# First late query group moved into the last edge turn, positive part kept in PSUM, early node statistics spread over the linear stage

### What does this kernel compute?

```python
xn = _layernorm(x)
x = x + gnn(xn, ...) + mix(xn)            # edge attention + linear attention
x = x + ffn(_layernorm(x), ...)           # slice attention

def mix(x, Wq, Wkv, Wproj, bproj):        # 8 heads of 32
    q = elu(x @ Wq.T) + 1                 # = min(exp(q), 1) + max(q, 0)
    k = elu(x @ Wk.T) + 1;  v = x @ Wv.T
    D_inv = 1 / maximum(q . k.sum(nodes), 1e-6)
    context = k.T @ v                     # per head
    return (q @ context * D_inv) @ Wproj.T + bproj

def ffn(x, W_x, b_x, W_slice, b_slice, temperature, ...):
    x_mid = x @ W_x + b_x
    slice_weights = softmax((x_mid @ W_slice + b_slice) / temp)
    ...
```

### What does the change do?

- The queries of group 2 are made on TensorE at the start of the last edge turn, into banks 3 and 4; ScalarE evaluates them during that turn, and VectorE adds the two parts right after its last addition to `acc`, before the softmax sums. Block 8 is attended and scaled ahead of the rest of the preparation, which moves to banks 0, 1 and 5.
- For every group ScalarE now takes the exponential first and writes the positive part back to its PSUM bank; `elu` reads it from there instead of from SBUF. The exponential of the late groups goes to another piece of SBUF.
- The statistics of blocks 0 to 7 are taken one by one in the linear loop, behind `scale_att` of blocks 13 to 20. Their square root and reciprocal follow at blocks 22 and 23, slice blocks 0 and 1 are normalised and transposed at the end of the linear loop, and the square root and reciprocal of blocks 8 to 24 are taken apart, the reciprocal behind `slice_top` of block 1.
- A clearing of `ctxk` is dropped.

```diff
@@ -198,7 +198,8 @@
         ctxk = sb("ctxk", [P, FC, P + 4])
         late_qT = arena[:, L0 + 2048:L0 + 4096].rearrange("p (s c n) -> p s c n", s=2, c=FC)
         early_qT = spare[:, 1024:2048].rearrange("p (c n) -> p c n", c=FC)
-        q_exp = spare[:, 0:FC * 512].rearrange("p (c n) -> p c n", c=FC)
+        early_qexp = spare[:, 0:FC * 512].rearrange("p (c n) -> p c n", c=FC)
+        late_qexp = arena[:, FC * 512:2 * FC * 512].rearrange("p (c n) -> p c n", c=FC)
         att_lin = sb("att_lin", [P, 2, FC * P])
         attT_lin = sb("attT_lin", [P, 2, FC, P])
         den_lin = sb("den_lin", [P, 2, FC, 4])
@@ -285,6 +286,10 @@
         NCH = -(-NB // 4)
         xq = [early_xq] * (EARLY // 4) + [late_xq[k % 2] for k in range(NCH - EARLY // 4)]
         qT = [early_qT] * (EARLY // 4) + [late_qT[:, k % 2] for k in range(NCH - EARLY // 4)]
+        q_exp = [early_qexp if qn < EARLY // 4 else late_qexp for qn in range(NCH)]
+        q_bank = lambda qn, c: pb[(5 if qn == 0 else 3 if qn == EARLY // 4 else 0) + c]
+        shared = (pb[0], pb[5])
+        early_sums = lambda b: range(b - EARLY - 5, b - EARLY - 4) if EARLY + 5 <= b < 2 * EARLY + 5 else range(0)
         last_block = lambda b: TAIL if b == NB - 1 else P
         width = lambda qn: min(512, N - qn * 512)
 
@@ -598,12 +603,12 @@
 
 
             def elu_part(qn, c):
-                n, bank = width(qn), pb[5 + c if qn == 0 else c]
+                n, bank = width(qn), q_bank(qn, c)
                 act.wait_ge(S("q_ps"), qn * FC + c + 1)
-                s_.activation(qT[qn][:, c, 0:n], bank[:, 0:n], ACT.Relu).then_inc(S("qrelu_ready"), 1)
                 if qn > 0:
                     act.wait_ge(S("q_ready"), (qn - 1) * FC + c + 1)
-                s_.activation(q_exp[:, c, 0:n], bank[:, 0:n], ACT.Exp).then_inc(S("qexp_ready"), 1)
+                s_.activation(q_exp[qn][:, c, 0:n], bank[:, 0:n], ACT.Exp).then_inc(S("qexp_ready"), 1)
+                s_.activation(bank[:, 0:n], bank[:, 0:n], ACT.Relu).then_inc(S("qrelu_ready"), 1)
 
             def elu_parts(qn):
                 if 0 < qn < EARLY // 4:
@@ -689,41 +694,55 @@
             for g_ in range(LOOPS * 3, NSG):
                 turn(g_, g_ % 3, g_ // 3)
 
+            elu_parts(EARLY // 4)
             for k in range(2):
                 act.wait_ge(S("wxT_ps"), k + 1)
-                s_.activation(wxT[:, k * 2:k * 2 + 2, :].rearrange("p q f -> p (q f)"), pb[3 + k][:, :], ACT.Copy).then_inc(S("wxT_ready"), 1)
-            elu_parts(EARLY // 4)
+                s_.activation(wxT[:, k * 2:k * 2 + 2, :].rearrange("p q f -> p (q f)"), shared[k][:, :], ACT.Copy).then_inc(S("wxT_ready"), 1)
             for c in range(FC):
                 act.wait_ge(S("comb_ps"), c + 1)
-                s_.activation(comb[:, c, :], pb[3 + c][:, :], ACT.Copy).then_inc(S("comb_ready"), 1)
+                s_.activation(comb[:, c, :], shared[c][:, :], ACT.Copy).then_inc(S("comb_ready"), 1)
             act.wait_ge(S("bias_ps"), 1)
-            s_.activation(bias_b[:, :], pb[2][:, :], ACT.Copy).then_inc(S("bias_b_ready"), 1)
+            s_.activation(bias_b[:, :], pb[1][:, :], ACT.Copy).then_inc(S("bias_b_ready"), 1)
+
+            def normalise_slice(b, u):
+                s_.activation(xn4[:, u % 4, :], x_sb[:, ds(b, 1), :].rearrange("p b f -> p (b f)"), ACT.Identity,
+                              bias=nmr[:, ds(b, 1)], scale=rstd[:, ds(b, 1)]).then_inc(S("xn_ready"), 1)
+
+            def take_slice(b, u):
+                act.wait_ge(S("xnT_ps"), NB + b + 1)
+                s_.activation(xnT[:, u % 2, :, :].rearrange("p c n -> p (c n)"), pb[u % 2][:, 0:FC * P], ACT.Copy).then_inc(S("xnT_ready"), 1)
             for b in range(EARLY, NB):
                 if b % 4 == 0 and b // 4 + 1 < NCH:
                     elu_parts(b // 4 + 1)
                 take_turned(b)
-
-            act.wait_ge(S("stats"), 3)
-            s_.activation(rstd[:, :], rstd[:, :], ACT.Sqrt).then_inc(S("sqrt_done"), 1)
+                if b == NB - 3:
+                    act.wait_ge(S("stats"), 3)
+                    s_.activation(rstd[:, 0:EARLY], rstd[:, 0:EARLY], ACT.Sqrt).then_inc(S("sqrt_done"), 1)
+                if b == NB - 2:
+                    act.wait_ge(S("rstd_ready"), 3)
+                    for k in range(2):
+                        normalise_slice(k, k)
+            for k in range(2):
+                take_slice(k, k)
+            act.wait_ge(S("stats"), 4)
+            s_.activation(rstd[:, EARLY:NB], rstd[:, EARLY:NB], ACT.Sqrt).then_inc(S("sqrt_done"), 1)
 
             def node_block(b, u):
                 if u >= 4:
                     act.wait_ge(S("swx_ps"), b - 3)
-                s_.activation(xn4[:, u % 4, :], x_sb[:, ds(b, 1), :].rearrange("p b f -> p (b f)"), ACT.Identity,
-                              bias=nmr[:, ds(b, 1)], scale=rstd[:, ds(b, 1)]).then_inc(S("xn_ready"), 1)
-                act.wait_ge(S("xnT_ps"), NB + b + 1)
-                s_.activation(xnT[:, u % 2, :, :].rearrange("p c n -> p (c n)"), pb[u % 2][:, 0:FC * P], ACT.Copy).then_inc(S("xnT_ready"), 1)
+                normalise_slice(b, u)
+                take_slice(b, u)
 
             def slice_exp(b, u):
                 act.wait_ge(S("logit_ready"), b + 1)
                 for h in range(H):
                     lg = logit[:, u % 2, h * G:(h + 1) * G]
                     s_.activation(lg, lg, ACT.Exp, bias=top[:, u % 2, h:h + 1]).then_inc(S("lexp_ready"), 1)
-            act.wait_ge(S("rstd_ready"), 3)
-            for b in range(4):
+            for b in range(2, 4):
+                slice_exp(b - 2, b - 2)
                 node_block(b, b)
-                if b > 0:
-                    slice_exp(b - 1, b - 1)
+            slice_exp(2, 2)
+            act.wait_ge(S("rstd_ready"), 4)
             with act.Fori(0, (NB - 5) // 4) as i:
                 for u in range(4, 8):
                     node_block(i * 4 + u, u)
@@ -922,7 +941,7 @@
                 pe.wait_ge(S(f"xq_here{qn % 2}"), (qn // 2 + 1) * 16)
                 pe.wait_ge(S("q_ready"), max(qn - 1, 0) * FC + (c + 1 if qn else 0))
                 for f in range(FC):
-                    ins = mm(pb[5 + c if qn == 0 else c][:, 0:n], wqT[:, f, c * P:(c + 1) * P], xq[qn][:, f, 0:n], start=f == 0, stop=f == FC - 1)
+                    ins = mm(q_bank(qn, c)[:, 0:n], wqT[:, f, c * P:(c + 1) * P], xq[qn][:, f, 0:n], start=f == 0, stop=f == FC - 1)
                 ins.then_inc(S("q_ps"), 1)
 
             def queries(qn):
@@ -977,45 +996,52 @@
                 if g_ == NSG - 2:
                     pe.wait_ge(S("itemp_ready"), 1)
                     mm(pb[2][:, :], ones[0:1, :], itemp_r, start=True, stop=True).then_inc(S("itemp_ps"), 1)
+                if g_ == NSG - 1:
+                    pe.wait_ge(S("ld_mix"), 32)
+                    queries(EARLY // 4)
                 turn(g_, g_ % 3, g_ // 3)
 
-
+            pe.wait_ge(S("slice2_ready"), 1)
+            attend(EARLY)
             pe.wait_ge(S("ld_wx"), 16)
             for k in range(2):
                 for q in range(2):
                     for c in range(FC):
-                        ins = tr(pb[3 + k][:, (q * FC + c) * P:(q * FC + c + 1) * P], wx_nat[:, c, (2 * k + q) * P:(2 * k + q + 1) * P], ident[:, :])
+                        ins = tr(shared[k][:, (q * FC + c) * P:(q * FC + c + 1) * P], wx_nat[:, c, (2 * k + q) * P:(2 * k + q + 1) * P], ident[:, :])
                 ins.then_inc(S("wxT_ps"), 1)
-            pe.wait_ge(S("slice2_ready"), 1)
+            pe.wait_ge(S("acc_added"), STEPS + 3)
             for q in range(PAIRS):
-                ins = mm(pb[2][0:1, q * P:(q + 1) * P], bx_col[:, q:q + 1], slice2t[:, q * P:(q + 1) * P], start=True, stop=True)
+                ins = mm(pb[1][0:1, q * P:(q + 1) * P], bx_col[:, q:q + 1], slice2t[:, q * P:(q + 1) * P], start=True, stop=True)
             ins.then_inc(S("bx_ps"), 1)
-            pe.wait_ge(S("ld_mix"), 32)
-            pe.wait_ge(S("acc_added"), STEPS + 3)
-            queries(EARLY // 4)
             pe.wait_ge(S("wxT_ready"), 2)
             for c in range(FC):
                 for q in range(PAIRS):
-                    ins = mm(pb[3 + c][:, q * P:(q + 1) * P], wxT[:, q, c * P:(c + 1) * P], slice2t[:, q * P:(q + 1) * P], start=True, stop=True)
+                    ins = mm(shared[c][:, q * P:(q + 1) * P], wxT[:, q, c * P:(c + 1) * P], slice2t[:, q * P:(q + 1) * P], start=True, stop=True)
                 ins.then_inc(S("comb_ps"), 1)
             pe.wait_ge(S("bias_ready"), 1)
-            mm(pb[2][:, :], ones[0:1, :], bias_r, start=True, stop=True).then_inc(S("bias_ps"), 1)
+            mm(pb[1][:, :], ones[0:1, :], bias_r, start=True, stop=True).then_inc(S("bias_ps"), 1)
             pe.wait_ge(S("comb_ready"), FC)
             pe.wait_ge(S("bias_b_ready"), 1)
-            for b in range(EARLY, NB + 2):
-                if b < NB:
-                    if b % 4 == 0 and b // 4 + 1 < NCH:
-                        queries(b // 4 + 1)
```

(48 more changed lines are left out.)

### Where does the old version spend its time?

One profiled execution on the slowest core, in us unless ns is written; L12 is line 12 of the kernel. 1 busy time (PEld: TensorE's weight loads), 2 busy tenths in 40 slices (PEclk: granted clock), 3 DMA queues, 4 the chain that ended last, 5 costly groups with the idle time before them and its releaser, 6 DMA issues.

```text
span 1160.6 us, 17313 instructions
## 1 busy us (share of the span) xinstructions
PE 960.5 (83%) x4680; PEld 720.1 (62%) x4681; DVE 712.0 (61%) x1633; ACT 549.3 (47%) x1304; POOL 480.1 (41%) x516
## 2 busy tenths in 40 slices
PE   2999999999877787777778777777877767999998
PEld 2778777777665665656656666565654543333787
DVE  2623422222346868878887788887877785776322
ACT  0345333333265656666665656666602225775220
POOL 2101000002677767777776777777704101333000
PEclk9999999999978989999998999999979897999599
DMA  9353332332455445454554544545421000000011
GB/s 304 133 194 132 129 125 122 125 125 116 170 161 167 145 131 181 142 177 144 155 165 128 172 150 143 175 142 180 108 78 53 23 1 0 0 0 0 1 46 66
DMA packets 58054, 136.65 MB, mean 118 GB/s; under 512 B 10785, under 2 KB 35101, under 8 KB 51486
## 3 DMA queue, kind: packets, MB, share of 16 engines
q0 software_dynamic: 20288, 57.31, 17.9%
q1 hardware_dynamic: 31902, 73.35, 16.9%
q10 hardware_dynamic: 5824, 5.51, 1.4%
HBM read 101.04 MB, written 35.09 MB: 117 GB/s over the span
## 4 chain that ended last, share of the span: by engine, by line
PE 57%; DVE 23%; issue 6%; ACT 4%; DVEq 4%; POOL 3%; DMA 2%; SPq 1%; ACTq 0%; POOLq 0%
PE bank L809 15%; PE bank L885 11%; DVE arena L1311 5%; PE bank L786 4%; PE bank L870 4%; PE bank L1113 4%; PE bank L794 3%; DVE work L1273 3%; DVE arena L1302 3%; POOL arena L469 3%; DVE work L1281 2%; PE bank L1023 2%; DVEq L51 2%; PE bank L1030 2%; ACT work L721 2%
## 5 line engine op out<-in xcount | busy, mean ns | idle before, releaser
L469 POOL DMA_INDIRECT arena<-table,idxT x416 | 395.9, 952 | 147.4 <-issue 117.4
L1311 DVE TENSOR_TENSOR arena<-arena,bank 128x264 f32 x416 | 177.8, 427 | 74.2 <-PE bank L885 61.8
L809 PE MATMUL bank<-arena,spare 128*128 128x264 f32 x800 | 189.5, 390 | 3.8 <-ACT arena L553 3.8
L885 PE MATMUL bank<-arena,weights 128*128 128x264 f32 x544 | 159.3, 426 | 35.4 <-DVE arena L1311 22.3
L809 PEld LDWEIGHTS bank<-arena,spare 128*128 128x128 f32 x800 | 148.2, 191 | 28.3 <-ACT arena L553 5.4
L885 PEld LDWEIGHTS bank<-arena,weights 128*128 128x128 f32 x544 | 99.8, 204 | 56.0 <-DVE arena L1311 26.7
L1302 DVE TENSOR_TENSOR arena<-arena,bank 128x1024 f32<-128x1024 f32 x104 | 124.8, 1202 | 1.6 <-ACT arena L660 1.1
L1202 DVE COPY arena<-bank 128x264 f32<-128x264 f32 x100 | 43.2, 432 | 133.1 <-PE bank L809 133.1
L786 PE MATMUL bank<-adst,work 128*128 x832 | 108.1, 286 | 19.1 <-issue 19.0
L786 PEld LDWEIGHTS bank<-adst,work 128*128 128x128 f32 x832 | 103.8, 203 | 27.9 <-issue 27.1
L885 PE MATMUL bank<-arena,spare 128*128 128x264 f32 x288 | 78.6, 406 | 26.5 <-DVE arena L1311 15.7
(11 more groups left out here) (256 smaller groups left out, 1453.2 us busy)
## 6 DMA issues: line engine op xcount, KB each, us to landing
dst_bc<-dstl SPq DMA_DIRECT2D x26, 1024.0 KB
table<-arena SPq DMA_DIRECT2D x25, 1056.0 KB, 3.9
arena<-table,idxT POOLq DMA_INDIRECT x416
xnT_kept<-spare SPq DMA_DIRECT2D x25, 128.0 KB, 1.8
out<-spare SPq DMA_DIRECT2D x24, 128.0 KB, 1.7
arena<-in_L_gnn_W ACTq DMA_DIRECT2D x1, 2048.0 KB, 9.7
arena<-in_L_gnn_W_t ACTq DMA_DIRECT2D x2, 1024.0 KB, 13.8
x_sb<-in_x SPq DMA_DIRECT2D x1, 2048.0 KB
```

The source lines that it names most:

```text
L469: g.indirect_dma_start(rows[:, g_ % 3, t, :], None, table_rows, bass.IndirectOffsetOnAxis(idxT[:, k:k + 1].bitcast(U32), 0)).then_inc(S(f" ...
L809: ins = mm(pb[2 + r % 2][:, 0:ROW], xnT[:, s, c, :], w_t[:, c, r, :], start=(c == 0), stop=(c == FC - 1))
L885: mm(sums[(u * SG + t) % 3][:, 0:ROW], oh[mo][:, t, :], rows[:, slot, t, :], start=True, stop=True).then_inc(S("msg_ps"), 1)
L1311: tt(at, at, sums[(u * SG + t) % 3][:, 0:ROW], ALU.add).wait_op(S("acc_added"), added_before, "sem-ge").then_inc(S("acc_added"), 1)
```

### How fast was the old version?

| | |
|---|---|
| median of 3 runs | 1164.55 us (1161.63 to 1165.21) |
| the profiled execution | 1162.41 us, its span 1160.6 us |
| TensorE busy | 960.5 us (83%) |
| VectorE busy | 712.0 us (61%) |
| ScalarE busy | 549.3 us (47%) |
| GpSimd busy | 480.1 us (41%) |

### Did it help?

New time over old: 0.9847, so faster.

| | before | changed |
|---|---|---|
| median | 1164.88 us (4 runs, 1161.63 to 1170.10) | 1147.62 us (4 runs, 1144.58 to 1150.49) |
| ratio, 95% interval | | 0.9847 (0.9803 to 0.9892) |
| the profiled execution | 1162.41 us, span 1160.6 | 1150.49 us, span 1148.6 |

The account below looks back on a forecast made before the run. VectorE was taken to set the pace, with one serial chain between linear loop and first slice block. Terms: 11.6 + 5.5 - 3 - 0.7 + 0.6 = 14.0 us gained, so 1150.5 us, 8 times in 10 between 1145 and 1156.

Parts of the forecast that it names:

- The chain behind the linear loop: From block 24's last statistics to the first slice_top: 12.3 us less 0.7 left after the change, 11.6 us gained.
- The price of the sums in the loop: Eight sums of 0.68 us enter the linear loop, 5.4 us, waits for queries hide perhaps 2.4: 3 us lost.
- The front of the linear stage: Elu additions reading PSUM escape GpSimd and the 3.81 us wait shrinks, less held `acc` additions: 5.5 us gained net.
- The hoist: First elu pair moved ahead of GpSimd work: counts little, since comb and the bias row bar the loop until about 893.
- The reciprocal and square root: The later reciprocal and the square root were to cost 0.7 us.
- The clock: A busier TensorE was to give back about 0.6 us in clock.
- The strongest way to be slower: Front gives nothing; sums and square-root table load stall TensorE at every block: about 1169 us; slower given 0.03.

### Why was the prediction right, and where a size was off?

The forecast was 1150.5 us (1145 to 1156), 14.0 us faster; measured were 1147.62 us and a ratio of 0.9847 (0.9803 to 0.9892). Two causes of about the same size make the gain, and the trace parts them: from a common instant in the last edge turn to the fourth slice_top, the kernel before takes 110.0 us and the changed one 96.5 us. With only the exponential and positive part rearranged so that elu reads one operand from PSUM it takes 102.6 us (7.4 less), with only the early statistics moved and slice blocks 0 and 1 prepared ahead 103.6 us (6.5 less), with both 95.7 us. The third part, making the first late queries in the last edge turn, adds nothing: with all three it is 96.5 us. In the front a single trace is good to about 1.4 us only: two kernels with the same code up to block 13 differ by that much there, as the last edge turn ran at a lower clock in one.

That the total came within 3 us is in part luck. The terms without the clock add up to 13.4 us, and 13.5 came by the fourth slice_top, but the sums cost 1.3 us more than forecast and the front gave 1.0 more, and the 0.7 us of the reciprocal was a clock effect. The last 2.8 us came behind the slice stage, where the forecast had nothing. The common instant of all times below is VectorE's read of the temperature row in the last edge turn.

- **The chain behind the linear loop: 11.6 us forecast, 11.3 measured.** From scaling block 24 to the first slice_top, before takes 18.1 us and the changed kernel 6.7. Before, eight sums of 0.68 us, the square root, normalising, a transpose and logits stood in one chain, with VectorE idle for 5.54 us at its end; after, VectorE runs through. All four kernels measured with the statistics moved show 6.72 us.
- **The price of the sums in the loop: 3 us forecast, 4.3 measured at the same clock.** The loop from block 13 to 24 takes 31.05 us without the sums and 35.31 with them where TensorE's granted clock is 1.00 (all three parts against the hoist and elu's operand in PSUM without the moved statistics). The forecast had 2.4 of 5.4 us vanish in VectorE's waits for queries; in truth about 1 us did (the growth also holds the early reciprocal). VectorE is busy for 26.4 of the 31.05 us, with a single wait longer than 0.2 us, of 1.4 us, so there was little to hide in. Before the change the clock was 0.95 in this stretch and the loop took 31.7 us, so the changed kernel lost only 3.6 us there: the higher clock gave back about 0.65 us, as much as the forecast's 0.6. With only the statistics moved the clock was 0.91 and the loop took 36.8 us; what set the clock in each kernel is not shown.
- **The front of the linear stage: 5.5 us forecast, 6.5 measured, all of it from PSUM.** The mechanism was named rightly: an addition with both operands in SBUF does not run beside a GpSimd instruction, one with an operand in PSUM does. The pair that took 5.10 us takes 1.27, the wait of 3.81 us for the next queries is gone, and the addition of `acc` of block 8 is held for 2.70 us in its place. Cutting GpSimd's 4.51 us addition into eight, with elu left in SBUF, brought the pair to 1.86 us and block 13 forward by 5.8 us, which shows that the hold lasts for the rest of the GpSimd instruction that is running. The Trainium skill, "SBUF — State Buffer", section "Who interferes with whom", says that a VectorE instruction with two SBUF inputs contends with a GpSimd instruction that reads SBUF, and one with at most one SBUF input, outside its two-port modes, does not. The traces agree: 5.10 against 1.27 us.
- **The hoist: expected to count little, and it counts nothing, but not for the reason given.** The forecast had `comb` and the bias row bar the linear loop. They do set its start: its first query starts 25.4 us after the common instant, 24.6 us before the change. With block 8 moved back into the loop it started at 21.6 us, and still the end stayed where it was (275.1 against 275.0 us), because GpSimd's last addition ends 35.2 us after the instant in both and VectorE's next two-operand SBUF addition is held until 35.5. In the changed kernel the hoisted elu (1.28 us) also stands ahead of the softmax sums that GpSimd waits for. Whether that costs anything is not shown: block 13 is scaled at 41.07 us, against 40.16 without the hoist and 41.51 without hoist and moved statistics, and those two have the same code up to there.
- **The reciprocal and square root: 0.7 us forecast; 0.7 came, by luck.** From the first to the fourth slice_top it took 12.7 us before and 13.4 after (columns: stretch, length, busy us and count of TensorE, its weight loads, VectorE, ScalarE and GpSimd, granted clock, DMA share and rate):

```profile
966.63:979.31 12.68, 9.90 (x23) 4.14 (x23) 7.74 (x15) 9.85 (x31) 2.58 (x4) 0.87 0.00 1
956.72:970.12 13.40, 9.35 (x19) 3.69 (x17) 7.93 (x19) 9.28 (x30) 2.28 (x4) 0.75 0.00 0
```

VectorE is busy only 0.2 us longer, but the granted clock fell from 0.87 to 0.75. With only the statistics moved, and the reciprocal just as late, the clock was 0.86 and the stretch took 12.4 us, less than before; with only elu's operand in PSUM it was 0.95 and 11.8 us. So the extra time goes with the clock and not with the two operations.
- **The clock: 0.6 us forecast, the term that was mis-sized most.** Ahead of the fourth slice_top it gave back 0.65 us in the loop and took 0.7 in the first slice blocks. The 2.8 us that came beyond that lie behind the slice stage, in the small products of the token attention. The rows for the stretch from 110 us after the fourth slice_top (same columns), in before:

```profile
1089.31:1097.31 8.00, 7.94 (x46) 6.41 (x45) 4.09 (x7) 3.48 (x7) 0.00 (x0) 0.50 0.00 0
1097.31:1105.31 8.00, 8.00 (x29) 6.66 (x29) 1.54 (x3) 0.93 (x2) 0.00 (x0) 0.50 0.01 2
```

and in the changed kernel:

```profile
1080.12:1088.12 8.00, 7.75 (x50) 6.31 (x49) 4.08 (x7) 3.98 (x7) 0.00 (x0) 0.61 0.00 0
1088.12:1096.12 8.00, 7.45 (x41) 6.15 (x41) 2.23 (x4) 2.03 (x4) 0.00 (x0) 0.79 0.01 2
```

Before, TensorE stays at its lower level (1.2 of 2.4 GHz) for all 16 us and does 75 matmuls; after, it is partly back at the higher one and does 91. This is not shown to be due to the moved statistics: the kernel before with GpSimd's addition cut, which has none of them, shows the same tail as the changed kernel (178.5 to 178.6 us from the fourth slice_top to the end, as in all kernels with moved statistics; before 181.3, with only elu's operand in PSUM 180.1, with that and the hoist 181.3). The cause stays open.

The strongest way to be slower, sums and table load stalling TensorE at every block for more than the chain gives back, did not come: the sums cost 4.3 us, or 5.1 with the lower clock of one kernel, against 11.3 us, and from block 13 to 24 VectorE has no wait longer than 0.15 us in the changed kernel.

### What carries over to other kernels?

When a VectorE row is several times its usual length, look at what GpSimd runs at that moment before looking at VectorE: move one operand to PSUM, or cut the GpSimd instruction into short ones. Ask then which two-operand SBUF instruction comes next in line, as it will be held until the same end, and getting to it sooner buys nothing. Work taken out of a serial chain behind a loop pays even where the loop it moves into is lengthened by most of it (4.3 of 5.4 us), if the chain holds waits for other engines too (11.3 us in all here). Before a small difference between two traces is put down to the code, compare the granted clock of the stretch: it moved 0.7 us in 13 here.

### What did the runs show of the hardware beyond that?

- A held instruction is shown as busy, not as idle: the pair of 5.10 us and the addition of 2.70 us count in VectorE's busy time. VectorE's 712.0 us busy fell to 705.3 us with nearly the same work.
- Cutting the 4.51 us GpSimd addition of 2048 elements into eight of 256 made it 6.69 us, about 0.27 us more for each piece, VectorE's additions in between included.
- The hold ends with the GpSimd instruction. In the kernel before, the two additions of the 6.45 us pair took 2.83 and 3.69 us, and the first of the 5.10 us pair 4.50; each ended 0.55 us after the GpSimd instruction beside which it had begun.
- Instructions of VectorE with one input in SBUF were not held: the reciprocal of the denominators took 0.20 us beside GpSimd and 0.20 us without it.
